# A vision-transformer layer: patch loads and output stores issued from ScalarE, and a new order on four engines

## The edit

The functions `load` and `store` move from SyncE's program to ScalarE's, with the same waits, and their calls stand at new places in ScalarE's list. The lists of TensorE, ScalarE and VectorE get a new order, and the slot lists of the two rings follow TensorE's. GpSimd's list is as before. No work is added or dropped.

```diff
-        front_slots = [("F", "x2", 0), ("F", "gram", 0), ("F", "gram", 1), ("B", "k", 2), ...
+        front_slots = [("F", "gram", 0), ("F", "gram", 1), ("B", "k", 2), ..., ("F", "q", 2), ("G", "x2", 0)]
-        rest_slots = [("Z", "tokenT", 0), ..., ("B", "pv", 2), ("A", "token", 0), ("A", "token", 1)]
+        rest_slots = [("Z", "token", 1), ("Z", "tokenT", 0), ..., ("B", "pv", 2), ("A", "token", 0)]
...
 SyncE
-            def load(G, t):
-            def store(Z):
...
-                if G is not None:
-                    load(G, 0)
...
-                    store(Z)
...
 TensorE, the start of a turn
                     score_step(B, 2)
-                if F is not None:
-                    norms(turn, F)
+                if Z is not None:
+                    tokens(turn, Z, 1)
+                if F is not None:
                     gram(turn, F, 0)
                     gram(turn, F, 1)
...
 TensorE, the end of a turn
                 if F is not None:
-                    qk(turn, F, "q", 2)
+                    score_step(F, 0)
+                if G is not None:
+                    norms(turn, G)
                 if B is not None:
                     pv(turn, B, 2)
-                if F is not None:
-                    score_step(F, 0)
+                if A is not None:
+                    tokens(turn, A, 0)
+                if F is not None:
                     score_step(F, 1)
-                if A is not None:
-                    tokens(turn, A, 0)
-                    tokens(turn, A, 1)
...
 ScalarE
+            def load(G, t):
+                prior = (G, t - 2) if t >= 2 else (G.back(1), t + 2)
+                if prior[0].exists():
+                    act.wait_ge(*front.holds("tok", *prior))
+                    take_wait()
+                src = xt[G.index()]
+                if t < NT - 1:
+                    act.dma_start(patches[t % 2][:], src[:, :, cols_of(t)]).then_inc(patches_in[t % 2], 16)
+                else:
+                    for j in range(2):
+                        act.dma_start(patches[t % 2][:, :, j * HALF:(j + 1) * HALF], src[:, :, TAIL0:NP])\
+                            .then_inc(patches_in[t % 2], 16)
+            def store(Z):
+                act.wait_ge(*rest.gone("out", Z, NT - 1))
+                take_wait()
...
                     high_out(B, 0)
+                if G is not None:
+                    load(G, 2)
+                if B is not None:
                     exps(B, 9)
                     high_probs(B, 8)
...
                     high_probs(B, 9)
-                    exps(B, 10)
...
+                if G is not None:
+                    load(G, 3)
+                if B is not None:
                     high_probs(B, 10)
...
 VectorE, the end of a turn
                     recips(B, 13)
                 if F is not None:
+                    row_minima(F, 0)
+                if B is not None:
+                    low_out(B, 2)
+                if F is not None:
+                    low_q(F, 2)
                     masks(F, 1)
-                if B is not None:
-                    low_out(B, 2)
-                if F is not None:
-                    row_minima(F, 0)
                     row_minima(F, 1)
-                    low_q(F, 2)
                     recips(F, 0)
                 if A is not None:
                     tokens(turn, A)
```

More of the change, by code:

```diff
@@ L288, in build @@
         T4, C4 = range(NT), range(PAIRS)
-        front_slots = [("F", "x2", 0), ("F", "gram", 0), ("F", "gram", 1), ("B", "k", 2), ("B", "v", 0),
[3 rows of a table removed]
-        rest_slots = [("Z", "tokenT", 0), ("Z", "tokenQ", 0), ("Z", "s2", 0), ("A", "pv", 3), ("Z", "attnT", 0),
[5 rows of a table removed]
+        front_slots = [("F", "gram", 0), ("F", "gram", 1), ("B", "k", 2), ("B", "v", 0), ("B", "v", 1),
[3 rows of a table added]
+        rest_slots = [("Z", "token", 1), ("Z", "tokenT", 0), ("Z", "tokenQ", 0), ("Z", "s2", 0), ("A", "pv", 3),
[5 rows of a table added]
         front = Ring([bank(f"front{n}") for n in range(2)], pair_of_sems(front_slots), front_slots)
@@ L492, in body @@
                     turn_probs(B, 1)
-                if G is not None:
-                    load(G, 1)
-                if B is not None:
                     turn_probs(B, 2)
@@ L503, in body @@
                     turn_probs(B, 6)
-                if G is not None:
-                    load(G, 2)
+                if A is not None:
+                    turn_z2(A)
                 if B is not None:
                     turn_probs(B, 7)
-                if A is not None:
-                    turn_z2(A)
-                if Z is not None:
-                    store(Z)
-                if B is not None:
                     turn_probs(B, 8)
-                if G is not None:
-                    load(G, 3)
-                if B is not None:
                     turn_probs(B, 9)
@@ L792, in body @@
                     score_step(B, 3)
+                    score_step(B, 4)
                 if Z is not None:
@@ L798, in body @@
                     vals(turn, B, 0)
-                    score_step(B, 4)
                 if Z is not None:
@@ L806, in body @@
                 if B is not None:
-                    score_step(B, 5)
-                    score_step(B, 6)
+                    vals(turn, B, 2)
                 if Z is not None:
                     mixes(turn, Z, 0)
-                if B is not None:
-                    vals(turn, B, 2)
-                if Z is not None:
                     mixes(turn, Z, 1)
@@ L816, in body @@
                     qk(turn, B, "q", 3)
+                    score_step(B, 5)
+                    score_step(B, 6)
                     vals(turn, B, 3)
@@ L837, in body @@
                     pv(turn, B, 0)
-                    score_step(B, 9)
                 if G is not None:
@@ L843, in body @@
                 if B is not None:
+                    score_step(B, 9)
+                if F is not None:
+                    gram(turn, F, 3)
+                if B is not None:
                     score_step(B, 10)
                 if F is not None:
-                    gram(turn, F, 3)
+                    qk(turn, F, "k", 0)
                 if B is not None:
@@ L852, in body @@
                     score_step(B, 11)
-                    score_step(B, 12)
-                if F is not None:
-                    qk(turn, F, "k", 0)
                 if A is not None:
@@ L858, in body @@
                     logits(turn, A, 1)
+                if B is not None:
+                    score_step(B, 12)
+                    score_step(B, 13)
                 if G is not None:
@@ L865, in body @@
                     tok(turn, G, 3)
-                if B is not None:
-                    score_step(B, 13)
                 if A is not None:
@@ L872, in body @@
                     qk(turn, F, "k", 1)
+                    qk(turn, F, "q", 1)
                 if A is not None:
@@ L875, in body @@
                 if F is not None:
-                    qk(turn, F, "q", 1)
+                    qk(turn, F, "q", 2)
                 if A is not None:
@@ L879, in body @@
                 if F is not None:
-                    qk(turn, F, "q", 2)
+                    score_step(F, 0)
+                if G is not None:
+                    norms(turn, G)
                 if B is not None:
                     pv(turn, B, 2)
-                if F is not None:
-                    score_step(F, 0)
-                    score_step(F, 1)
                 if A is not None:
                     tokens(turn, A, 0)
-                    tokens(turn, A, 1)
+                if F is not None:
+                    score_step(F, 1)
             over_images(body)
@@ L906, in _ @@
             act.wait_ge(setup_vec, 3)
+            def load(G, t):
[13 more added lines that the diff above has]
+                take_wait()
+                n = Z.index()
+                act.dma_start(out[n, 0:TAIL0, :].rearrange("(t p) e -> p t e", p=P),
+                             res[:, 0:NT - 1, :]).then_inc(out_stored, 16)
+                act.dma_start(out[n, TAIL0:TOKENS, :], res[0:LIVE, NT - 1, :]).then_inc(out_stored, 16)
             def exps(B, s):
@@ L1031, in body @@
                 if B is not None:
-                    high_q(B, 1)
-                if F is not None:
-                    high_z(F, 1)
-                if Z is not None:
-                    high_sw(Z, 3)
+                    high_q(B, 2)
                 if A is not None:
@@ L1043, in body @@
                     high_out(A, 2)
+                if F is not None:
+                    norms(turn, F)
+                if A is not None:
                     high_probs(A, 13)
                 if B is not None:
-                    high_q(B, 2)
                     exps(B, 0)
                     exps(B, 1)
-                if F is not None:
-                    norms(turn, F)
-                if B is not None:
                     high_probs(B, 0)
```

(116 more changed lines are left out.)

## The program it belongs to

```python
h = einsum('bnk,ek->bne', patches, W) + b              # tokenizer
# attention, 8 heads of 64: each token sees its 32 nearest neighbours of z = layernorm(h)
adj = top_k(-(d2(z, z) + big * eye), 32)
h = h + softmax(where(adj, q @ k.T * SCALE, -inf)) @ v @ Wout + bout
# slice attention on z2 = layernorm(h), 64 slices a head
sw = softmax((x_mid @ W_slice + b_slice) / temp)       # slice weights
token = (fx_mid.T @ sw) / (sw.sum(tokens) + 1e-5)      # one token for each slice
out_slice = softmax(q_t @ k_t.T * SCALE) @ v_t         # attention among slice tokens
h = h + (out_slice @ sw.T) @ W_out + b_out
```

## Where the time went without the edit

| what | value |
|---|---|
| time, median of 3 runs | 2854.86 us |
| the profiled execution's own time | 2857.86 us |
| its span | 2856.1 us |
| TensorE busy | 2657.9 us (93%) |
| VectorE busy | 2418.7 us (85%) |
| GpSimd busy | 2225.4 us (78%) |
| ScalarE busy | 1957.8 us (69%) |
| TensorE busy from 400 to 2400 us | 1943.89 of 2000 us |
| TensorE, VectorE, ScalarE, GpSimd busy from 1400 to 1484 us | 81.67, 75.16, 61.02, 69.66 of 84 us |
| granted TensorE clock from 400 to 2400 us | 1.00 |
| the DMA queue of all transposes, loads and stores | 372.68 MB, 71.6% of 16 engines |

### Its profile

The page is one execution under the profiler, slowest core; times in us unless marked ns, Lnnn a source line. Parts: engine busy times, 40 slices in busy tenths (PEclk is TensorE's granted clock), DMA queues, the critical chain, the costliest instruction groups (busy, mean ns, idle before and its releaser), DMA issues. The chain is left out here.

```text
span 2856.1 us, 62271 instructions
## 1 busy us (share of the span) xinstructions
PE 2657.9 (93%) x18466; PEld 1587.0 (56%) x18466; DVE 2418.7 (85%) x6701; ACT 1957.8 (69%) x4293; POOL 2225.4 (78%) x2596
## 2 busy tenths in 40 slices
PE   3799999999999999999999999999999999999875
PEld 2445555555555565555556555555555555655443
DVE  3888989888898988889988889898888989888742
ACT  1477777677777767777777777776777777777642
POOL 1488888888888888888888888888888888888752
PEclk8899999999999999999999999999999999999987
DMA  3477777777777777787788777768868777876641
GB/s 121 88 146 137 143 140 130 144 138 129 143 143 136 133 143 135 128 147 144 129 139 142 132 140 143 138 131 144 140 126 145 144 136 132 146 133 117 125 88 35
DMA packets 1362193, 376.67 MB, mean 132 GB/s; under 512 B 1271584, under 2 KB 1360448, under 8 KB 1361856
## 3 DMA queue, kind: packets, MB, share of 16 engines
q1 hardware_dynamic: 1361856, 372.68, 71.6%
HBM read 56.07 MB, written 14.45 MB: 25 GB/s over the span
## 5 line engine op out<-in xcount | busy, mean ns | idle before, releaser
L1604 POOL TENSOR_TENSOR probs<-en,probs 128x448 f16<-128x448 f32 x896 | 953.1, 1083 | 144.9 <-ACT probs L924 141.1
L913 ACT ACTIVATE sm<-sm,nmx 128x448 f32<-128x448 f32 x896 | 587.6, 658 | 224.7 <-DVE nmx L1228 224.4
L1598 POOL TENSOR_SCALAR en<-sm,rec 128x448 f32<-128x448 f32 x896 | 574.3, 653 | 186.2 <-DVE rec L1235 182.4
L924 ACT ACTIVATE probs<-sm,rec 128x448 f16<-128x448 f32 x896 | 552.5, 659 | 80.7 <-DMA probsT<-probs 36.8
L1228 DVE CUSTOM_DVE_ANT_0 sm<-scores,mask 128x448 f32<-128x448 f32 x896 | 520.5, 618 | 47.3 <-ACT probs L924 41.4
L628 PE MATMUL front<-wtok_s,patches 128*128 128x256 f32 x1536 | 361.0, 385 | 12.8 <-DVE bias_rows L1151 11.0
L628 PEld LDWEIGHTS front<-wtok_s,patches 128*128 128x128 f32 x1536 | 288.2, 191 | 79.1 <-issue 22.6
L1311 DVE MATCH_REPLACE8 score<-top,score 128x448 f32<-128x448 f32 x512 | 307.9, 608 | 0.4
L1309 DVE MAX8 top<-score 128x8 f32<-128x448 f32 x512 | 292.1, 611 | 1.2
L618 PE MATMUL rest<-probsT,v_h 128*64 128x448 f16 x2048 | 242.7, 359 | 0.1
L553 PE MATMUL front<-zT,wqkv_h 128*128 128x448 f16 x512 | 182.5, 356 | 11.1 <-DVE k_l L1151 8.3
(11 more groups left out here) (209 smaller groups left out, 7468.4 us busy)
## 6 DMA issues: line engine op xcount, KB each, us to landing
patches<-xt SPq DMA_DIRECT2D x96, 384.0 KB, 4.0
probsT<-probs SPq DMA_TRANSPOSE x1024, 3.3
patches<-xt SPq DMA_DIRECT2D x64, 192.0 KB, 3.4
out<-res SPq DMA_DIRECT2D x32, 384.0 KB
swT<-sw_hl SPq DMA_TRANSPOSE x128, 3.2
out<-res SPq DMA_DIRECT2D x32, 57.0 KB
probsT<-wqkv SPq DMA_DIRECT2D x1, 1024.0 KB, 6.1
probsT<-wout SPq DMA_DIRECT2D x2, 512.0 KB, 7.5
```

What stands on the lines that cost most here:

```text
L913: A_(sm[n][:], sm[n][:], ACT.Exp, scale=-1.0, bias=nmx[:, n:n + 1], accum_out=den[:, n:n + 1]).then_inc(exp_done, 1)
L924: A_(probs[n][:, 0, 0:NP], sm[n][:], ACT.Copy, scale=rec[:, n:n + 1]).then_inc(high_done, 1)
L1598: G_.tensor_scalar(en[j][:], sm[n][:], rec[:, n:n + 1], 1.0, ALU.mult, ALU.mult)\
L1604: G_.tensor_tensor(probs[n][:, 1, 0:NP], en[j][:], probs[n][:, 0, 0:NP], ALU.subtract)\
```

## Expected

TensorE was taken to bound the kernel; 1.0 to 1.2 us a turn gained by the order, less 0.2 us for ScalarE's issues, was put at net 0.9 us x 32 = 29 us, giving 2826 us, range 2790 to 2868.

## Timing with the edit

The edit cost 1.4% of the run time.

The changed kernel takes 2894.73 us (median of 4 runs, 2890.44 to 2898.42) against 2853.7 us before in the same comparison: a ratio of 1.014, 95% interval 1.0118 to 1.0161. It is slower by 41 us; 2826 us was forecast.

The account below looks back on a forecast made before the run.

Parts of the forecast that it names:

- The order's gain: TensorE before the second token group: freeing the bank sooner and two score steps between groups save 1.0 to 1.2 us a turn.
- the wait before the second token group: TensorE's largest wait, 1.5 us a turn, for the bank that VectorE frees with the low part of pv 2.
- the attention transpose: TensorE's wait for this transpose, 0.45 us a turn, was expected to stay.
- the gram product: TensorE's wait at this product, 0.4 us a turn, was expected to stay.
- the charge for the queue: ScalarE issuing loads and stores and waiting for the token product; as it idles 23 us of 84, charged 0.2 us a turn.
- TensorE hardly waits for transposes: SyncE's transpose queue loses its 6.0 us a turn wait for token products, which was to pay nothing directly.
- The way to slower: ScalarE, held by patch loads, delays exponentials and evictions; TensorE waits another 1 us a turn, about 2885 us; slower 0.28.

## Afterwards

### Why the prediction was wrong

It said 2826 us, faster, from a gain of the order and a small charge for the queue. The kernel took 2894.73 us, and two terms have to be judged apart.

**The order's gain was right, in place and in size.** The forecast was that VectorE's low part before its masks frees the bank about 1 us sooner and that two score steps between the token groups cover the rest: 1.0 to 1.2 of 1.5 us a turn. The new order with loads and stores left in SyncE's queue took 2826.56 us, ratio 0.989. From 400 to 2400 us the wait before the second token group, 35.4 us in 24 turns, went wholly, and the attention transpose kept nearly the wait that was expected of it (11.1 to 13.2 us). Two smaller waits came out otherwise: that of the gram product, 7.8 us, was to stay and went, and the norms product now waits 5.5 us in 25 turns for GpSimd's diagonal. How long the turns are can be read from the first and the last start of the logits products (us, behind the three durations in ns). Before:

```profile
L553 PE MATMUL rest<-wlog_h,z2T x256: 376/379/631, 215.5 to 2808.7; 128*128 128x512 f16 x128
```

The order alone:

```profile
L553 PE MATMUL rest<-wlog_h,z2T x256: 376/379/634, 223.9 to 2779.4; 128*128 128x512 f16 x128
```

The changed kernel:

```profile
L518 PE MATMUL rest<-wlog_h,z2T x256: 376/379/634, 228.7 to 2852.5; 128*128 128x512 f16 x128
```

Between the first and the last image lie 31 turns. Before they take 2593.2 us, with the order alone 2555.5, so the order gives 37.7 us or 1.2 us a turn, the upper end of the forecast; but the first logits come 8.4 us later, and 30 us were measured. That the order alone ends at the forecast's 2826 us is chance: that sum had 0.2 us a turn for the queue in it, and nothing for the start. With the new queue the 31 turns take 2623.8 us, 68.3 us or 2.2 us a turn more than with the order alone. The granted clock from 400 to 2400 us is 1.00 in all three.

**The step that failed is the charge for the queue: 0.2 us a turn, where it is 2.1** (2894.73 less 2826.56 us, 68 us / 32). The prediction looked for the price at ScalarE: 0.55 us for an issue, and waiting for token products. Neither shows in the changed kernel. ScalarE computes on while a transfer is issued: an eviction starts at 1491.54 while the issue of a load, 0.55 us from 1491.06, still runs, and another eviction starts at 1494.48 together with the issue of the store. Its busy time is 1967.9 us, after 1957.8 before. The 68 us are net of a second difference: the changed kernel also issues the transpose of z2 (the normalized input of the slice stage) earlier in SyncE's list. With that put back and the new queue kept the kernel took 2916.07 us, so the queue by itself costs 89.5 us there.

**The main cause is that the output store now runs beside the z2 transpose.** In one queue the store was issued when the issue of the transpose was over. From a second queue it is issued 0.44 us behind the transpose, and the transpose lands after 7.3 us instead of 4.6 (medians of 32 images). TensorE comes to the first logits, the products that read it, about 6 us behind the issue, so it waits: 31.6 us from 400 to 2400 us, in 23 turns, 1.4 us a turn. With the store alone moved up ScalarE's list, clear of the transpose, the landing was 4.4 us, that wait 0.4 us from 400 to 2400 us, and the time 2853.72 us: 41 of the 68 us came back.

The sentence of the prediction that led astray is that TensorE hardly waits for transposes and so the queue pays nothing. It was true of the kernel before (no such wait from 400 to 2400 us), but it is no statement of how much later a transpose may land. That could be read there: issue at 1468.91, landing about 4.5 us later, first logits at 1475.74, so some 2.3 us of room. The changed kernel has less (TensorE is ready 6.2 us behind the issue, median of 23 turns, so 1.6 us over a landing of 4.6), and the store costs 2.7. The old room was too small as well: with the old order and the new queue TensorE waits 25.1 us for this transpose in 18 turns.

The Trainium skill, page "DMA: Bandwidth & Descriptors", section "Issuing engines are not separate DMA queues", says that transfers issued from different engines run on the same 16 DMA engines and interleave, and that issuing from several engines saves only the sequencer's time to initiate. The trace agrees in that both queues move bytes in the same stretch: in the 7.5 us behind the issue of the z2 transpose, mean of 26 turns, SyncE's queue moved 792 KB and ScalarE's 472 KB after the change, against 1474 KB of SyncE's queue before. It does not show on which engine each transfer ran, so the sharing is the likely reason that the transpose slows, and not a measured one.

**The way to slower was seen in the wrong place.** It was priced at about 2885 us, near the result, but as ScalarE being held by loads in program order, so the nearness is chance. In the changed kernel the third load is issued at 1491.06, when the token product that it waits for (from 1486.35 for 2.86 us) is over, and the fourth at 1503.66, when its product (from 1496.71 for 2.86 us) is; neither holds ScalarE for that. With the old order and the new queue (2912.17 us) there is such a hold at the fourth load, 47.1 us in 23 turns, so the new order suits that call better.

**What is settled and what is open of the other 27 us** (2853.72 us with the store moved up, less 2826.56). The start is one part. SyncE could issue the first load right behind the constants, while ScalarE has its part of the setup ahead of its list. The order alone has it here:

```profile
11.78 32.64 SPq L402 DMA_DIRECT2D patches<-xt  x3
```

The changed kernel, in ScalarE's queue, here:

```profile
38.56 9.22 ACTq L882 DMA_DIRECT2D patches<-xt  x3
```

The first scores start at 105.77 and 110.81 us, so about 5 us go there. The rest lies in the turns: with the store moved up, first to last logits take 2579.0 us, 23.5 us more than with the order alone. Loads slow transposes as the store does: with the first load moved away from the last slice-weight transpose, that one landed after 3.5 us instead of 5.1 and TensorE's wait for it vanished (6.9 us), but the time stayed at 2852.12 us and other waits grew by 9 us. With the second load moved instead, that transpose landed no sooner (5.1 us) and the time was 2850.71 us, no difference that these runs can tell. So the cost of the loads in ScalarE's list is not put down to one of them, and where the rest of it arises stays open.

### What to carry to other kernels

Before a transfer is moved to a second queue, read for each transfer that is already in flight there how long it takes from issue to landing and when its reader comes; a wait of zero says nothing of the room that is left. Two queues give up the order that one queue kept: place a large store or load where no transfer is moving that the critical engine needs soon; here that was worth 41 us for one moved call. When a change holds two ideas, run each alone: here one gave 30 us and the other took 68. List every queue's order when you do so: a swap in SyncE's list, easily overlooked, was worth 21 us of it.

### What the runs showed of the hardware

- A transpose of 512 KB (z2T) landed after 4.6 us with the store behind it in the same queue, after 7.3 us with the store (441 KB) issued 0.44 us later from another queue, and after 4.4 us with the store out of its way.
- A smaller one, the last slice-weight transpose of a turn, landed after 3.5 us instead of 5.1 when a patch load issued 1.1 us ahead of it was moved away. A load issued 2.9 us behind it, moved away, changed nothing (5.1 us).
- The issue of a 384 KB load from ScalarE (0.55 us in the record) ran beside ScalarE's activations; behind the two issues of a split load (1.37 us) the next activation started only when both were over (1420.31 after 1420.21, old order with the new queue).
- Long waits of ScalarE did not keep a kernel from being the fastest: with the new order and one queue (2826.56 us), ScalarE waits 128.9 us from 400 to 2400 us for transposes of probabilities, up to 5.7 us at a time.
